# Self-attention that divides head outputs by the softmax sums, with GpSimd in 256-column pieces

## What was changed

Divide later, regroup the matmuls, cut GpSimd's instructions.

The exponentials are turned and weighed as they are. The reciprocals of the four sums of a group are spread over 64 columns each (`recip_widen`), turned by TensorE (`turn_recip`), copied to SBUF (`recip_out`), and multiplied into the head output in PSUM (`o_scale`). TensorE now takes a group's scores in one run of twelve matmuls, turns the group before in two runs, and weighs that same group at the end of the iteration. Two of four turned tiles are copied out by VectorE in k = 0, one of four in k = 3. One VectorE instruction takes the maxima of two tiles. There are six slots of exponentials instead of four. In k = 0 all V projections follow the first scores. GpSimd's long instructions are cut to 256 columns. The diff, cut to its core:

```diff
+TURNED_BY = {0: ["act", "dve", "act", "dve"], 3: ["act", "dve", "act", "act"]}
+PROB_SLOTS = 6
...
@@ GpSimd
+        def pieces(width):
+            return [slice(at, at + min(PIECE, width)) for at in range(0, width, PIECE)]
...
-                    pool.tensor_tensor(c.high, c.raw, zero[:, 0:1].to_broadcast([P, c.width]), ALU.add)\
-                        .then_inc(*(c.high_done[0], 1))
+                    for at in pieces(c.width):
+                        ins = pool.tensor_tensor(c.high[:, at], c.raw[:, at],
+                                                 zero[:, 0:1].to_broadcast([P, PIECE]), ALU.add)
+                    ins.then_inc(*(c.high_done[0], 1))
...
-            pool.tensor_tensor(rot_k[:, 1, :], rot_k[:, 1, :], rope_sin[:, :], ALU.mult)\
-                .then_inc(z.k_sin, 1)
+            for at in pieces(N):
+                ins = pool.tensor_tensor(rot_k[:, 1, at], rot_k[:, 1, at], rope_sin[:, at], ALU.mult)
+            ins.then_inc(z.k_sin, 1)
...
@@ TensorE
+            def turn_recip(g):
+                pe.wait_ge(z.recip_wide, g + 1)
+                pe.wait_ge(z.probs_t[TURNED_BY[k][2]], turned_so_far(k, g, 2))
+                for pair in range(2):
+                    of_heads = recips_wide[:, g % 2, 2 * pair:2 * pair + 2, :]
+                    ins = pe.transpose(bank[TURN_BANKS[0]][:, pair * P:pair * P + P],
+                                       of_heads.rearrange("p h d -> p (h d)"), ident[:, :])
+                ins.then_inc(z.recip_turned, 1)
...
-            for s in range(HP):
-                for a in range(per):
...
-                    score(s, a, 0)
-                    if k == 0 and g >= 2:
...
-                        weigh(g - 2)
...
-                    if g:
-                        turn(g - 1, 0)
-                        turn(g - 1, 1)
-                    if k == 0 and a == 0 and s + 1 < HP:
-                        next_qk(s + 1, 1)
-                    if k == 3 and s + 2 < HP:
-                        next_qk(s + 2, 0)
...
-                    score(s, a, 2)
-                    if g:
-                        turn(g - 1, 2)
-                        turn(g - 1, 3)
...
+            for g in range(last + 1):
+                s, a = divmod(g, per)
+                score(g)
+                if g == 0 and k == 0:
+                    values()
+                if g:
+                    turn(g - 1, 0)
+                    turn(g - 1, 1)
+                if k == 0 and s + 1 < HP and g:
+                    if a == 0:
+                        next_k(s + 1, (0, 1, 2))
+                    else:
+                        next_q(s + 1)
+                if k == 3 and s + 2 < HP:
+                    next_q(s + 2)
...
+                if g:
+                    turn(g - 1, 2)
+                    turn(g - 1, 3)
+                if k == 0 and s + 1 < HP and a == 0 and g:
+                    next_k(s + 1, (3, 4, 5))
+                if k == 3 and s + 2 < HP:
+                    next_k(s + 2)
+                if g:
+                    turn_recip(g - 1)
...
+                if g:
+                    weigh(g - 1)
...
@@ VectorE
-                dve.tensor_reduce(neg_max[:, n % 8:n % 8 + 1], bank[SCORE_BANKS[i]][:, :], AX.X,
-                                  ALU.max, negate=True).then_inc(z.neg_max, 1)
+                dve.tensor_reduce(neg_max[:, n % 8:n % 8 + 2], score_banks[:, 2 * pair:2 * pair + 2, :],
+                                  AX.X, ALU.max, negate=True).then_inc(z.neg_max, 1)
...
-            def normalise(g, i):
-                n = 4 * g + i
-                dve.wait_ge(z.recip, n // 2 + 1)
-                dve.tensor_scalar(probs[:, i, :], probs[:, i, :], recips[:, n % 8:n % 8 + 1], None,
-                                  ALU.mult).then_inc(z.probs, 1)
...
+        def o_scale(k, g):
...
+            dve.tensor_tensor(bank[self_o_bank(k, g)][:, at], bank[self_o_bank(k, g)][:, at],
+                              of_query[:, g % 2, :], ALU.mult).then_inc(z.o_scaled, 1)
...
+            def recip_widen(g):
...
+                dve.tensor_copy(recips_wide[:, g % 2, :, :],
+                                recips[:, n:n + 4].unsqueeze(2).to_broadcast([P, 4, DH]))\
+                    .then_inc(z.recip_wide, 1)
...
+            def turned_out(g, i):
...
+                dve.tensor_copy(probs_t(nq)[:, i % 2, :, it * P:it * P + P],
+                                bank[TURN_BANKS[i % 2]][:, :].rearrange("p (j i) -> p j i", j=JT))\
+                    .then_inc(z.probs_t["dve"], 1)
```

More of the change, by code:

```diff
@@ L29 @@
 CHUNK = 1024
+PIECE = 256
 SLOTS = 4
@@ L66, with turned_so_far @@
 NORMALISES = {1: ["pool"] * HP, 4: ["pool", "pool", "pool", "dve"]}
+TURNED_BY = {0: ["act", "dve", "act", "dve"], 3: ["act", "dve", "act", "act"]}
+PROB_SLOTS = 6
+def turned_so_far(k, g, i):
+    by = TURNED_BY[k]
+    return g * by.count(by[i]) + number(by, i)
 def number(engines, g):
@@ L81, in self_o_bank @@
 def self_o_bank(k, g):
-    return PROJ_BANK if k == 0 and g == 2 * HP - 2 else O_BANK
+    if k == 0:
+        return PROJ_BANK if g == 2 * HP - 1 else O_BANK
+    return 0 if g == HP - 1 else O_BANK
 def cross_o_bank(k, g):
@@ L142, in build @@
     k_swapped = sb("k_swapped", [P, HP, P])
-    bank = [ctx.enter_context(nc.psum_tensor(f"bank{i}", [P, 512], F32)) for i in range(8)]
+    score_banks = ctx.enter_context(nc.psum_tensor("score_banks", [P, 4, 512], F32))
+    bank = [score_banks[:, i, :] for i in range(4)]
+    bank += [ctx.enter_context(nc.psum_tensor(f"bank{i}", [P, 512], F32))[:, :] for i in range(4, 8)]
     def q_parts(par, nq):
@@ L428, in scale_ada @@
             pool.wait_ge(*chunks[f"ada{e}"].arrived)
-            weights = ada_by_channel(e)
-            pool.tensor_tensor(weights, weights, cond.unsqueeze(1).to_broadcast([P, 4, D]), ALU.mult)\
-                .then_inc(ada_scaled, 1)
+            for c in range(4):
+                weights = ada_by_channel(e)[:, c, :]
+                ins = pool.tensor_tensor(weights, weights, cond, ALU.mult)
+            ins.then_inc(ada_scaled, 1)
         def norm_std(m):
@@ L446, in add_bias @@
             pool.wait_ge(normed, HT * (norm_of(k, half) + 1))
-            xh = x[:, half * HT:half * HT + HT, :]
-            pool.tensor_tensor(xh, xh, out_bias[:, k, :].unsqueeze(1).to_broadcast([P, HT, D]),
-                               ALU.add).then_inc(biased, 1)
+            for t in tiles(half):
+                ins = pool.tensor_tensor(x[:, t, :], x[:, t, :], out_bias[:, k, :], ALU.add)
+            ins.then_inc(biased, 1)
         def rotate_k(s):
@@ L540, in _, with mm_parts @@
         PRODUCTS = ((0, 0), (1, 0), (0, 1))
-        def mm_parts(to, weights, acts, low_done, acts_turned=False, begins=True, ends=True):
+        def mm_parts(to, weights, acts, low_done, acts_turned=False, begins=True, ends=True,
+                     only=None):
             steps = [(kt, w, y) for w, y in PRODUCTS for kt in range(len(weights))]
             for n, (kt, w, y) in enumerate(steps):
+                if only and n not in only:
+                    continue
                 if n == 2 * len(weights):
@@ L620, in self_attention @@
             z, nq, per = sig[k], QUERIES[k], QUERIES[k] // HALF
-            def score(s, a, i):
-                g = (s * per + a) * 4
-                if g:
[L626 to L640, removed]
@@ L642, in turn, with score @@
-            def turn(g, i):
[L644 to L648, removed]
+            last = HP * per - 1
+            def score(g):
+                s, a = divmod(g, per)
+                if a == 0:
+                    pe.wait_ge(z.q_high, s + 1)
+                    pe.wait_ge(z.k_high, s + 1)
+                for pair in range(2):
+                    if g:
+                        pe.wait_ge(z.exp, 4 * (g - 1) + 2 * pair + 2)
+                    elif k == 3:
+                        pe.wait_ge(z.v, 2 * TT - 2 + 2 * pair)
+                    it = 2 * a + pair
+                    for j, (lo, hi) in enumerate(((0, 0), (0, 1), (1, 0))):
+                        if j == 1 and pair == 0 and a == 0:
+                            pe.wait_ge(z.q, s + 1)
+                        if j == 2 and pair == 0 and a == 0:
+                            pe.wait_ge(z.k, s + 1)
+                        for head in range(2):
+                            r = slice(DH * head, DH * head + DH)
+                            ins = mm(bank[SCORE_BANKS[2 * pair + head]][:, :],
+                                     q_parts(s % 2, nq)[hi][r, it * P:it * P + P],
+                                     k_parts(s % 2)[lo][r, :], start=(j == 0), stop=(j == 2))
+                    ins.then_inc(z.scores, 1)
@@ new lines, in turn @@
+            def turn(g, i):
+                n = 4 * g + i
+                pe.wait_ge(z.exp, n + 1)
+                if i >= 2:
+                    pe.wait_ge(z.probs_t[TURNED_BY[k][i - 2]], turned_so_far(k, g, i - 2))
+                elif i == 0 and g:
+                    pe.wait_ge(z.of_query, g)
```

(175 more changed lines are left out.)

244 lines of the change are left out of this document (65 added, 179 removed).

## The program it belongs to

```python
# layer 0: B, N, D = 4, 512, 256; 16 heads of 64; context of 64 rows of 192
h = _ada_ln(x, t, n1_w, n1_b);  x = _attn(h, h, q1, k1, v1, o1_w, o1_b, 16) + x
h = _ada_ln(x, t, n2_w, n2_b);  x = _attn(h, context, q2, k2, v2, o2_w, o2_b, 16) + x
h = _ada_ln(x, t, n3_w, n3_b);  x = _ff(h, ff_w1, ff_b1, ff_w2, ff_b2) + x
# layer 1: the same three sublayers, with rope on q and k
def _attn(x, ctx, Wq, Wk, Wv, Wo, bo, heads):
    ...
    sim = jnp.einsum('bhid,bhjd->bhij', q, k) * scale
    attn = jax.nn.softmax(sim, axis=-1)
    out = jnp.einsum('bhij,bjhd->bihd', attn, v).reshape(b, n, -1)
    return out @ Wo + bo
```

## Baseline

| what | value |
|---|---|
| median of 3 runs | 415.31 us (414.34 to 422.94) |
| profiled execution: time, span of its slowest core | 414.0 us, 412.0 us |
| TensorE (PE) busy in the span | 370.6 us, 90% |
| VectorE (DVE) busy | 306.3 us, 74% |
| ScalarE (ACT) busy | 231.7 us, 56% |
| GpSimd (POOL) busy | 215.0 us, 52% |
| normalising the probabilities (L1544, 96 tiles) | 70.8 us |
| GpSimd, one 256-column subtraction of a weight (L417) | 741 ns |
| GpSimd, one 1,024-column multiply (L430) | 2,408 ns |

### Its profile

One profiled execution on the slowest core, in us unless ns is written; L12 is line 12 of the kernel. 1 busy time (PEld: TensorE's weight loads), 2 busy tenths in 40 slices (PEclk: granted clock), 3 DMA queues, 4 the chain that ended last, 5 costly groups with the idle time before them and its releaser, 6 DMA issues.

```text
span 412.0 us, 7076 instructions; the slowest of 8 cores (408.9 to 412.0 us)
## 1 busy us (share of the span) xinstructions
PE 370.6 (90%) x2603; PEld 294.7 (72%) x2603; DVE 306.3 (74%) x619; ACT 231.7 (56%) x513; POOL 215.0 (52%) x259
## 2 busy tenths in 40 slices
PE   1899999999998889999999999997588898989987
PEld 0776666675665558999999899774365665879877
DVE  3687678788798973577756967669999997269563
ACT  2457677756876664178437325246667678442462
POOL 3797800205099920369623666676557673082660
PEclk9999999999999989999999999999989898999999
DMA  8931011104225220004200335010101113011000
GB/s 215 297 114 52 0 37 43 52 2 127 107 82 167 87 73 2 0 2 155 76 2 2 91 117 177 2 51 2 51 2 51 53 51 103 2 51 53 0 2 25
DMA packets 8832, 26.52 MB, mean 64 GB/s; under 512 B 1216, under 2 KB 2528, under 8 KB 8800
## 3 DMA queue, kind: packets, MB, share of 16 engines
q1 hardware_dynamic: 8512, 25.87, 19.4%
q10 hardware_dynamic: 288, 0.21, 0.2%
HBM read 25.82 MB, written 0.26 MB: 63 GB/s over the span
## 4 chain that ended last, share of the span: by engine, by line
PE 55%; DVE 23%; ACT 13%; issue 4%; DMA 2%; POOL 1%; SPq 0%; DVEq 0%; ACTq 0%
PE bank L552 31%; PE bank L662 8%; ACT probs L1151 7%; DVE probs L1544 6%; PE bank L650 5%; PE bank L636 5%; DVE neg_max L1531 3%; ACT probs_t_or_rot L1158 3%; PE bank L897 2%; DMA stage<-ada_w_dram 2%; PE bank L868 1%; DVE qk_or_ff_low L1497 1%; DVE ada_sums L1405 1%; ACT qk_or_ff_high L1124 1%; DVE h_low L1388 1%
## 5 line engine op out<-in xcount | busy, mean ns | idle before, releaser
L1151 ACT ACTIVATE probs<-bank,neg_max 128x512 f32<-128x512 f32 x96 | 65.6, 696 | 23.3 <-DVE neg_max L1531 23.2
L1544 DVE TENSOR_SCALAR probs<-probs,recips 128x512 f32<-128x512 f32 x96 | 70.8, 779 | 1.7
L1531 DVE TENSOR_REDUCE neg_max<-bank 128x1 f32<-128x512 f32 x96 | 61.9, 679 | 8.7 <-PE bank L636 8.5
L1158 ACT ACTIVATE probs_t_or_rot<-bank 128x512 f32<-128x512 f32 x96 | 52.4, 601 | 16.1 <-PE bank L650 16.0
L650 PEld LDWEIGHTS bank<-ident,probs 128*128 128x128 f32 x384 | 42.4, 144 | 21.0 <-issue 14.0
L650 PE MATMUL bank<-ident,probs 128*128 128x128 f32 x384 | 54.1, 284 | 2.1 <-DVE probs L1544 2.1
L662 PE MATMUL bank<-probs_t_or_rot,v_or_q 128*64 128x256 f32 x384 | 50.1, 406 | 1.9 <-ACT probs_t_or_rot L1158 1.6
L552 PE MATMUL bank<-h_high,qk_or_ff_high 128*128 128x256 f32 (+1 forms) x150 | 38.4, 338 | 11.7 <-issue 6.9
L417 POOL TENSOR_TENSOR qk_or_ff_low<-stage,qk_or_ff_high 128x256 fp32r<-128x256 f32 (+1 forms) x60 | 42.5, 741 | 2.9 <-ACT qk_or_ff_high L1083 2.3
L662 PEld LDWEIGHTS bank<-probs_t_or_rot,v_or_q 128*64 128x64 f32 x384 | 28.0, 143 | 20.5 <-issue 10.1
L552 PE MATMUL bank<-h_low,qk_or_ff_high 128*128 128x256 f32 (+1 forms) x150 | 36.2, 324 | 2.8 <-DVE h_low L1388 2.8
(11 more groups left out here) (137 smaller groups left out, 830.3 us busy)
## 6 DMA issues: line engine op xcount, KB each, us to landing
stage<-w_out_dram SPq DMA_DIRECT2D x12, 512.0 KB, 3.4
stage<-w_qk_dram SPq DMA_DIRECT2D x7, 512.0 KB, 4.5
stage<-w_ff_dram SPq DMA_DIRECT2D x6, 512.0 KB, 3.5
stage<-ada_w_dram SPq DMA_DIRECT2D x5, 512.0 KB, 3.4
stage<-w_v_dram SPq DMA_DIRECT2D x4, 512.0 KB, 7.1
stage<-w_xq_dram SPq DMA_DIRECT2D x4, 512.0 KB, 3.4
stage<-ctx_k_dram SPq DMA_DIRECT2D x4, 384.0 KB, 3.3
stage<-ctx_v_dram SPq DMA_DIRECT2D x4, 384.0 KB, 5.0
```

The source lines that it names most:

```text
L1151: act.activation(probs[:, i, :], bank[SCORE_BANKS[i]][:, :], ACT.Exp, bias=neg_max[:, n % 8:n % 8 + 1], scale=1.0, accum_out=sums[:, n % 8 ...
L1158: act.activation(probs_t(nq)[:, i % 2, :, it * P:it * P + P], bank[TURN_BANKS[i % 2]][:, :].rearrange("p (j i) -> p j i", j=JT), ACT.Copy) ...
L1531: dve.tensor_reduce(neg_max[:, n % 8:n % 8 + 1], bank[SCORE_BANKS[i]][:, :], AX.X, ALU.max, negate=True).then_inc(z.neg_max, 1)
L1544: dve.tensor_scalar(probs[:, i, :], probs[:, i, :], recips[:, n % 8:n % 8 + 1], None, ALU.mult).then_inc(z.probs, 1)
```

## Expected

The prediction took TensorE to bound the first self-attention and VectorE the second, where TensorE would take over. Savings of about 6 and 8 us took 415.3 us to about 402 us, between 392 and 412.

## On the chip

Run time went up by 1.8%.

The changed kernel took 421.41 and 421.63 us, the kernel before 412.89 to 415.31 us: the ratio is 1.0177 (95% interval 1.0106 to 1.0249), slower by 1.8%. In two further runs, of 434.36 and 435.22 us, two cores of a die were granted a lower clock; such runs are left out of every time (a median) and every ratio given here. The profiled execution took 421.63 us, with a span of 419.8 us on its slowest core.

What follows compares the result with a forecast made beforehand.

Steps and rivals of the forecast that it cites:

- gain of 14 us: Whole kernel: about 6 us from the first self-attention and 8 us from the second, taken off 415.3 us.
- the 6 us that the first attention was to give: First self-attention: 0.85 us saved per head pair, over eight head pairs about 6 us.
- the 8 us of the second: Second self-attention: about 15 us of TensorE idle time, less 2 for new turns and 5 for rope chain and tail.
- the allowance in the sum: First self-attention: 0.6 us per head pair for waits and side runs, on top of 15.2 us of TensorE runs.
- VectorE's normalisation: Second self-attention: four passes of 837 ns per 256 queries, 3.3 us per group, removed; VectorE's new work about 1.5 us.
- becomes the bound: Second self-attention: with VectorE relieved, TensorE limits the stage; its idle time was 6.5 us in 30.
- GpSimd's pieces: GpSimd's cut instructions: claimed to make it slower, but with room before its results are needed; no size given.
- The rival named in the prediction: Both self-attentions: same-group weighing waits, idling TensorE 1.5 us per group, 36 us over 24, about 424 us; slower given 0.08.

## Looking back

### Why the prediction was wrong

The prediction was 402 us, between 392 and 412; the kernel took 421.5 us where the one before takes 414.

**Main cause.** The change put the first self-attention's work in an order in which TensorE waits: at the start for V's weights, in the groups for copies of tiles that it has only just turned, and at the end for a residual that stands behind the last weighing. With only the start and the end put in another order (the next pair's k projection ahead of V, the first tiles' residual ahead of the scaling of the last head output), the kernel took 417.5 us; with each group weighed one iteration later alone, it took 418.6 us; with both, 414.0 us, 1.0002 of the kernel before (0.9988 to 1.0015). All the division's new work is in that last kernel. Left out altogether, the division gave back only 4.4 us (417.1 us), and up to cross-attention only 1.2 us. So the order accounts for the loss of 7 us. The gain of 14 us that was forecast came in no run: the fastest, with VectorE's side work moved as well, took 413.1 us. Of the 6 us that the first attention was to give, most was never there, as the next paragraph shows; for the 8 us of the second the cause is argued from its trace.

**The first attention, where 6 us were to come.** The step that failed was the allowance in the sum: a head pair took 16.7 us and was to need 15.2 us of TensorE's runs (14.7 and 0.5 of new turns), and 0.6 us was allowed "for waits and runs beside it". The 2.0 us that the old pair held beyond its runs were taken for waits that the change removes. But in the kernel before TensorE was idle for 2.41 of 48 us in this stage, which is 0.8 us per pair. Most of the rest was work that stays, a side run for cross-attention, here in the pair that follows the one read, which has the same run at 70.39:

```profile
87.07 1.90 PE L826 MATMUL bank<-ctx_t,stage 96*128 96x64 f32 x16
```

This side run alone is three times the allowance (the later ones, for the values, take 1.1 us per pair). After the change TensorE was idle for 6.0 us in the four pairs of groups 4 to 12 (median core), 1.5 us per pair, where it had been idle for 0.7; and on the slowest core one weighing ran at a lower clock and took 3.47 us instead of 1.88. These pairs took 71.0 us instead of 67.1. The size that was hoped for is seen in one place: with start and end mended and each group weighed later, groups 8 to 12 took 31.9 us, 16.0 per pair, where the sum had 15.8 and the kernel before 16.6.

**The start and the end were not in the sum.** Only the steady groups were priced. The start cost 3.3 us: 1.9 us of idle time in 20 to 23 us and a granted clock of 0.66 in 23 to 28 where it had been 1.00. The end cost 4.2 us, of which 3.1 us are idle time of TensorE. The diff showed both: all V projections in one loop that waits for weights still being split, and the finishing of the first two token tiles moved behind the last weighing.

**The second attention, where 8 us were to come.** It gave 1.6 us. That VectorE's normalisation goes was right; that TensorE "becomes the bound" was not. The groups run in a closed loop of 9.4 us in which 4.6 us are VectorE's: two maxima, a copy, the low part of q and the rotation of the next q stand in a row, and the k projection waits for them. From the first group to the last the stage gained 4.2 us, and its tail took 2.6 us back. No run put this loop in another order, so its share of the missing gain is not shown; with the division left out it fell to 8.7 us per group and the attention to 82.7 us, from 88.3. A part of what was gained may be clock: before, the granted clock was 0.96 from 303 to 341 us and 0.93 from 341 to 365; after, 0.99 from 303 to 340 us and 1.00 from 340 to 373. How much was not tried.

**GpSimd's pieces.** The prediction held them to be slower, with room to spare. With the old widths the kernel took 425.5 us: the pieces saved 3 to 4 us.

**The rival named in the prediction**, that weighing would wait in its own group for turn, copy, turn, copy and the sums, was the right mechanism, at about an eighth of its price: it was put at 1.5 us per group in all 24; weighing one group later in the 16 groups of the first attention gave 3 us. That its 424 us lie close to the 421.5 measured is luck: the start, the end and the second attention's loop are not in it.

What stays open: groups 4 to 8 are still 3.9 us longer than before with the start, the end and the weighing all changed, and the kernel is level because groups 8 to 15 are 3.8 us shorter. TensorE's idle time in groups 4 to 8 is then 3.6 us, where it was 1.2. How the later weighing helps is also shown only in part: between groups 4 and 12 TensorE is idle for 6.0 us with it and without it. As to groups 4 to 8, the lower clock is not the reason alone: after the change all 8 cores had a mean granted clock of 0.96 in 64 to 103 us, where the kernel before had 1.00 on all 8 in its groups 4 to 8, but with start, end and weighing changed two cores were at 1.00 there and took 37.7 us for them all the same. Moving VectorE's side work shortened these groups by 3.1 us, but only beside the later weighing, and the groups next to them took nearly as much more; without the later weighing it made the kernel slower (422.5 us against 417.5 without that move). Scores taken in one run of twelve and maxima taken for two tiles at once were undone in no run.

### What to carry to other kernels

Take busy time off an engine and ask next what the others wait for in the new order: here VectorE lost 22 us of work and TensorE waited longer in the first attention. Before calling the rest of a period waiting time, look how much of it is idle: here 0.8 of 2.0 us. Price a change of order at the ends of a stage too, since 7.5 us went there, and draw the closed loop from one group to the next before calling an engine the bound. When two changes of order each seem to give little, run them together and apart: here 4 and 3 us came to 7.5, while a third change ate its gain.

### What the runs showed of the hardware that was not expected

TensorE's clock fell although the engine was hardly idle: from 60 to 77 us it was busy 15.34 of 17 us, and from 77 to 82 us its granted clock was 0.66, with a weighing at 3.47 us instead of 1.88. The table of the two states on the page "TensorE: Matmul & The Clock Gate" of the Trainium skill (Part 1) lists the lower clock as the idle state; here it came amid nearly dense work, with 1.66 us of idle time in all ahead of it.

A copy on VectorE from SBUF to SBUF waits for GpSimd: 281 ns at its shortest, up to 922 ns beside 256-column multiplies, up to 1,746 ns beside a 1,024-column one, and 2,512 ns beside four roundings of 256 columns in a row (2.32 us), which gave way to it at no point between them (2,508 to 2,521 ns on the 8 cores). The Trainium skill's page "GPSIMD Engine Reference" (Key points) says that GpSimd shares its SBUF interfaces with VectorE and that some of VectorE's instructions contend for them; these durations agree.
